# A mixture-of-experts layer in a fused kernel: 64 experts spread over seven pairs of heads instead of five, and their rows added to the tokens' rows in DRAM by accumulating indirect DMAs

### What is the reference?

```python
xn = layernorm(x)                                  # 1024 tokens, D = 256
x  = x + attention(xn) + experts(xn)               # layer 1; the two terms don't depend on each other
xn = layernorm(x)
x  = x + attention1(xn) + ffn1(xn)                 # layer 2

def attention(xn):                                 # 16 heads, gated, recurrent over the tokens
    ...                                            # q, k, v, s, g projections, two passes over 8 chunks of 128 tokens
    return (normalised(o) * gnw * silu(g)) @ Wo

def experts(xn):                                   # 64 experts, the best 8 for each token
    probs = softmax(xn @ gate_w.T)
    topk_w, topk_idx = top_k(probs, 8)
    combine = one_hot(topk_idx) * topk_w           # tokens x 64
    for e in range(64):
        h = silu(xn @ w13[e, :128].T) * (xn @ w13[e, 128:].T)
        out += combine[:, e] * (h @ w2[e].T)
```

### What was edited?

The 66 places of the experts' pipeline (64 experts and two to drain it) are now taken evenly from pair 1 up to the twelfth of the 16 steps of pair 7, so that 49 places lie in pairs 1 to 5, 10 in pair 6 and 7 in pair 7. A row of `xn_rows` gets longer: behind the 256 values of the token lie its 64 gate probabilities, so the gather of tokens also brings the weights (1280 instead of 1024 bytes a row); VectorE keeps the one weight of the expert in a small tile. The result leaves PSUM by two multiplications by that weight, one for each 96 rows, instead of one copy. The plain stores to `y_rows` are gone: two indirect DMAs from GpSimd add an expert's 2 x 96 rows to `y_sum`, which holds one row for each token (empty slots go to 192 spare rows of zeros). An add waits until the expert before has landed, and a result buffer is reused when its add has landed. `y_sum` is set to zero by plain DMAs in pair 0. When all adds have landed, one DMA of 1 MB brings `y_sum` back, and VectorE adds it to `acc` once, in the last pair, ahead of the last normalisation. The result gathers, the slot weights and the 64 weighted adds are gone.

```diff
-FIRST_EXPERT_PAIR, FIRST_COMBINE_PAIR = 1, 6
+FIRST_EXPERT_PAIR, LAST_EXPERT_TILE = 1, 12
+WX = D + E0
...
-    places = [(p, s) for p in range(FIRST_EXPERT_PAIR, FIRST_COMBINE_PAIR) for s in range(2 * TT)
-              if s not in ((0, 3) if p == FIRST_COMBINE_PAIR - 1 else (0, 3, 6))]
+    tiles = [(p, s) for p in range(FIRST_EXPERT_PAIR, NP) for s in range(2 * TT)]
+    tiles = tiles[1:len(tiles) - 2 * TT + LAST_EXPERT_TILE]
+    n = E0 + 2
+    places = [tiles[i * len(tiles) // n] for i in range(n)]
...
-    xn_rows = nc.dram_tensor("xn_rows", (T, D), F32, kind="Internal").ap()
-    y_rows = nc.dram_tensor("y_rows", (JUNK + 1, D), F32, kind="Internal").ap()
+    xn_rows = nc.dram_tensor("xn_rows", (T + CAP, WX), F32, kind="Internal").ap()
+    y_sum = nc.dram_tensor("y_sum", (T + CAP, D), F32, kind="Internal").ap()
...
 # SP
-                    if i is not None and i >= 2:
+                    if i is not None and 2 <= i < E0 + 2 - RING:
                         e = i - 2
-                        sp.wait_ge(s_ye, e + 2)
-                        rows = y_rows[e * CAP:(e + 1) * CAP, :]
-                        sp.dma_start(rows.rearrange("(h p) d -> p h d", h=2), y_sb[0:HC, e % 2, :, :]).then_inc(s_yst[e % 2], 16)
-                        if e + RING < E0:
-                            sp.wait_ge(s_we[e % RING], experts_loaded(e))
-                            sp.dma_start(wex[:, e % RING, :], w0[e + RING]).then_inc(s_we[e % RING], 16)
+                        sp.wait_ge(s_ys, e + 2)
+                        sp.wait_ge(s_we[e % RING], experts_loaded(e))
+                        sp.dma_start(wex[:, e % RING, :], w0[e + RING]).then_inc(s_we[e % RING], 16)
...
+            sp.dma_start(y_sum[0:T, :].rearrange("(p c) d -> p (c d)", p=P), zeros).then_inc(s_zero, 16)
...
+            sp.dma_start(xn_rows[0:T, D:WX].rearrange("(c p) e -> p c e", p=P), prob[:]).then_inc(s_probd, 16)
...
-            for i in range(4):
-                sp.wait_ge(s_yg[i], 16 * TOP0 * TT // 4)
+            sp.wait_ge(s_ys, 1 + E0)
+            for i in range(2):
+                sp.wait_ge(s_yst[i], 32 * (E0 // 2))
+            sp.dma_start(moe, y_sum[0:T, :].rearrange("(c p) d -> p c d", p=P)).then_inc(s_moe, 16)
...
 # GpSimd
             def gather_tokens(n):
                 if n >= RING:
                     pool.wait_ge(s_T, n - RING + 1)
+                    pool.wait_ge(s_keep, n - RING + 1)
...
-            def gather_results(t, k):
-                if t >= 2 and k % 4 == 0:
-                    pool.wait_ge(s_cadd, TOP0 * (t - 2) + k + 5)
-                g.indirect_dma_start(yg[:, t % 2, k, :], None, y_rows,
-                                     bass.IndirectOffsetOnAxis(ap=row_i[:, t, k:k + 1], axis=0)
-                                     ).then_inc(s_yg[2 * (t % 2) + k // 4], 16)
+            def add_results(n):
+
+                pool.wait_ge(s_ye, n + 2)
+                if n:
+                    pool.wait_ge(s_yst[(n - 1) % 2], 32 * ((n - 1) // 2 + 1))
+                for h in range(2):
+                    g.indirect_dma_start(y_sum, bass.IndirectOffsetOnAxis(ap=idx[0:HC, 2 * n + h:2 * n + h + 1], axis=0),
+                                         y_sb[0:HC, n % 2, h, :], None, compute_op=ALU.add).then_inc(s_yst[n % 2], 16)
...
                     if i is not None and i + RING - 1 < E0:
                         gather_tokens(i + RING - 1)
-                    if pair.combine and s == 0:
-                        for k in range(TOP0):
-                            gather_results(4 * (pair.off - FIRST_COMBINE_PAIR), k)
+                    if i is not None and i >= 2:
+                        add_results(i - 2)
...
 # VectorE
+            def keep_weights(n):
+                dve.wait_ge(s_T, n + 1)
+                V.tensor_copy(slot_w[0:HC, n % 4, :].unsqueeze(2), xg[0:HC, n % RING, :, D + n:D + n + 1]).then_inc(s_keep, 1)
+
             def expert_y(n):
                 dve.wait_ge(s_ys, n + 2)
-                dve.wait_ge(s_yst[n % 2], (n // 2 + 1) * 16)
-                V.tensor_copy(y_sb[0:HC, n % 2, :, :], YB[0:HC, :].rearrange("p (h d) -> p h d", h=2)).then_inc(s_ye, 1)
+                if n >= 2:
+                    dve.wait_ge(s_yst[n % 2], n // 2 * 32)
+                dve.wait_ge(s_keep, n + 1)
+                for h in range(2):
+                    last = V.tensor_scalar(y_sb[0:HC, n % 2, h, :], YB[0:HC, h * D:(h + 1) * D],
+                                           slot_w[0:HC, n % 4, h:h + 1], 0.5, ALU.mult, ALU.mult)
+                last.then_inc(s_ye, 1)
...
-                if pair.combine:
-                    dve.wait_ge(s_gD, pair.taken(pair.use("wo", 3))[1])
-                    add_results(TOP0, TOP0)
...
-                if pair.combine:
-                    add_results(2 * TOP0, 4)
...
                 if pair.last:
                     root_mean_square(pair, 1)
+                    dve.wait_ge(s_moe, 16)
+                    dve.wait_ge(s_gD, pair.taken(pair.use("wo", 3))[1])
+                    link(V.tensor_tensor(acc[:], acc[:], moe, ALU.add))
                     normalise(pair, 1)
```

More of the change, by code:

```diff
@@ L27 @@
 EP = E0 + 4
-FIRST_EXPERT_PAIR, FIRST_COMBINE_PAIR = 1, 6
+FIRST_EXPERT_PAIR, LAST_EXPERT_TILE = 1, 12
+WX = D + E0
 def expert_steps():
-    places = [(p, s) for p in range(FIRST_EXPERT_PAIR, FIRST_COMBINE_PAIR) for s in range(2 * TT)
-              if s not in ((0, 3) if p == FIRST_COMBINE_PAIR - 1 else (0, 3, 6))]
-    assert len(places) == E0 + 2
+    tiles = [(p, s) for p in range(FIRST_EXPERT_PAIR, NP) for s in range(2 * TT)]
+    tiles = tiles[1:len(tiles) - 2 * TT + LAST_EXPERT_TILE]
+    n = E0 + 2
+    places = [tiles[i * len(tiles) // n] for i in range(n)]
     return {place: i for i, place in enumerate(places)}
@@ L79, in __init__ @@
         self.first, self.last = off == 0, off == NP - 1
-        self.experts = FIRST_EXPERT_PAIR <= off < FIRST_COMBINE_PAIR
-        self.combine = off >= FIRST_COMBINE_PAIR
+        self.experts = off >= FIRST_EXPERT_PAIR
     def step(self, s):
@@ L184, in build @@
         fits = sb0("fits", TT, E0)
-        row_i = sb0("row_i", TT, 8, dt=I32)
+        token_m = sb0("token_m", TT)
         over_p = sb0("over_p", 1)
@@ L209, in build @@
         sc16 = sb0("sc16", 16)
-        room = sb0("room", RING * (WROW + 2 * D))
+        room = sb0("room", RING * (WROW + 2 * WX))
+        slot_w = sb0("slot_w", 4, 2)
+        empty = sb0("empty", P)
+        spare = sb0("spare", P)
         wex = room[:, 0:RING * WROW].rearrange("p (r n) -> p r n", r=RING)
-        xg_room = room[:, RING * WROW:RING * (WROW + 2 * D)]
+        xg_room = room[:, RING * WROW:RING * (WROW + 2 * WX)]
         xg = xg_room.rearrange("p (r h d) -> p r h d", r=RING, h=2)
         xgT = sb0("xgT", 2, KD, CAP)
-        yg = room[:, 0:2 * TOP0 * D].rearrange("p (a b d) -> p a b d", a=2, b=TOP0)
+        moe = room[:, 0:TT * D].rearrange("p (c d) -> p c d", c=TT)
         eT = sb0("eT", T)
@@ L282, in build @@
             s_gfull s_gD s_gA s_e s_eb s_rT s_sc s_mask s_out s_okD s_oA s_st s_stc s_sub s_pv s_th s_ms s_pw s_on
-            s_att s_chosen s_rank s_slot s_xnd s_zero s_rowhot s_colhot s_list0 s_colid s_idx s_flag s_flagi
-            s_T s_Te s_gus s_sl s_hs s_ys s_ye s_cadd s_w8
+            s_att s_chosen s_rank s_slot s_xnd s_zero s_rowhot s_colhot s_list0 s_colid s_idx s_flag s_flagi s_prob s_probd s_keep s_moe
+            s_T s_Te s_gus s_sl s_hs s_ys s_ye s_w8
             s_qkv s_qkve s_qms s_qpw s_thw s_wvv s_t3 s_t3e s_rqk s_done s_gates s_tick s_wh s_wl s_xh s_xl
@@ L290, in build @@
          s_ms, s_pw, s_on, s_att, s_chosen, s_rank, s_slot, s_xnd, s_zero, s_rowhot, s_colhot, s_list0, s_colid, s_idx,
-         s_flag, s_flagi, s_T, s_Te, s_gus, s_sl, s_hs, s_ys, s_ye, s_cadd, s_w8,
+         s_flag, s_flagi, s_prob, s_probd, s_keep, s_moe, s_T, s_Te, s_gus, s_sl, s_hs, s_ys, s_ye, s_w8,
          s_qkv, s_qkve, s_qms, s_qpw, s_thw, s_wvv, s_t3, s_t3e, s_rqk, s_done, s_gates, s_tick, s_wh, s_wl, s_xh, s_xl,
@@ L297, in build @@
         s_yst = [sem(f"s_yst{i}") for i in range(2)]
-        s_yg = [sem(f"s_yg{i}") for i in range(4)]
         s_bx = [sem(f"s_bx{i}") for i in range(RX)]
@@ L324, in _ @@
             sp.dma_start(gate1_sb[:], gate1).then_inc(s_gate[1], 16)
-            sp.wait_ge(s_c, 5)
-            sp.dma_start(y_rows[JUNK:JUNK + 1, :], pbd[0:1, 0, :, :].rearrange("p a b -> p (a b)")).then_inc(s_zero, 16)
             sp.wait_ge(s_xn, TT)
-            sp.dma_start(xn_rows.rearrange("(c p) d -> p c d", p=P), xn[:]).then_inc(s_xnd, 16)
+            sp.dma_start(xn_rows[0:T, 0:D].rearrange("(c p) d -> p c d", p=P), xn[:]).then_inc(s_xnd, 16)
             for e in range(RING):
@@ L350, in body @@
                     i = pair.step(s)
-                    if i is not None and i >= 2:
+                    if i is not None and 2 <= i < E0 + 2 - RING:
                         e = i - 2
-                        sp.wait_ge(s_ye, e + 2)
```

(69 more changed lines are left out.)

### Where does the old version spend its time?

One profiled execution on the slowest core, in us unless ns is written; L12 is line 12 of the kernel. 1 busy time (PEld: TensorE's weight loads), 2 busy tenths in 40 slices (PEclk: granted clock), 3 DMA queues, 4 the chain that ended last, 5 costly groups with the idle time before them and its releaser, 6 DMA issues.

```text
span 1103.9 us, 16510 instructions
## 1 busy us (share of the span) xinstructions
PE 955.6 (87%) x5540; PEld 818.4 (74%) x5540; DVE 693.6 (63%) x1413; ACT 390.4 (35%) x1135; POOL 413.9 (37%) x387
## 2 busy tenths in 40 slices
PE   3878798999899999989998997787659689999997
PEld 3656686888798788968887875565448578887786
DVE  5778666545554554466455566666466867655687
ACT  2334421443243234324432431330325545553221
POOL 3100540343145024404531075375120576662770
PEclk9988988999999899999999998998868689999999
DMA  5000130562165036405531332122056146685441
GB/s 194 34 1 11 40 90 1 147 185 84 33 185 174 26 92 187 137 1 161 181 103 33 101 116 70 45 71 74 0 211 262 52 144 181 183 150 120 141 141 39
DMA packets 63333, 115.91 MB, mean 105 GB/s; under 512 B 9489, under 2 KB 36242, under 8 KB 63250
## 3 DMA queue, kind: packets, MB, share of 16 engines
q1 hardware_dynamic: 47890, 77.06, 21.4%
q0 software_dynamic: 15360, 37.77, 13.5%
HBM read 88.57 MB, written 26.22 MB: 104 GB/s over the span
## 4 chain that ended last, share of the span: by engine, by line
PE 68%; DVE 18%; issue 5%; ACT 4%; DMA 2%; POOL 2%; DVEq 0%; POOLq 0%; ACTq 0%
PE bank L620 13%; PE bank L674 8%; PE bank L707 6%; PE bank L682 5%; PE bank L1013 5%; PE bank L730 4%; PE bank L870 3%; PE bank L1026 3%; PE bank L772 2%; PE bank L845 2%; PE bank L696 2%; DVE pbd L1549 2%; PE bank L775 2%; PE bank L848 2%; PE bank L851 2%
## 5 line engine op out<-in xcount | busy, mean ns | idle before, releaser
L485 POOL DMA_INDIRECT room<-xn_rows,idx x128 | 120.0, 938 | 352.1 <-PE bank L664 296.8
L568 POOL DMA_INDIRECT xn<-xn_rows,row_of x80 | 86.2, 1078 | 42.8 <-PE bank L1003 28.6
L674 PE MATMUL bank<-xgT,room 128*128 128x192 f32 x512 | 97.2, 335 | 0.0
L674 PEld LDWEIGHTS bank<-xgT,room 128*128 128x128 f32 x512 | 90.0, 196 | 5.1
L1484 DVE TENSOR_TENSOR masked<-bank,causal 128x256 f32<-128x256 f32 x128 | 53.5, 420 | 60.4 <-PE bank L730 60.0
L492 POOL DMA_INDIRECT room<-y_rows,row_i x64 | 64.9, 1015 | 35.6 <-issue 20.8
L1162 ACT ACTIVATE th<-bank 128x512 f32<-128x512 f32 x32 | 19.1, 598 | 156.3 <-PE bank L620 156.3
L1013 PE MATMUL bank<-wres,room 128*128 x320 | 67.7, 335 | 5.6 <-ACT room L1260 5.6
L1440 DVE COPY y_sb<-bank 96x512 f32<-96x512 f32 x64 | 43.9, 687 | 41.0 <-PE bank L682 41.0
L682 PE MATMUL bank<-room,hT_s 128*96 128x256 f32 x256 | 67.2, 386 | 0.3 <-DVE hT_s L1435 0.3
L845 PE MATMUL bank<-v_sb,masked 128*128 128x128 f32 x256 | 50.9, 286 | 19.1 <-DVE masked L1484 13.6
(11 more groups left out here) (297 smaller groups left out, 2549.5 us busy)
## 6 DMA issues: line engine op xcount, KB each, us to landing
room<-in_w SPq DMA_DIRECT2D x64, 384.0 KB, 3.8
y_rows<-y_sb SPq DMA_DIRECT2D x64, 192.0 KB, 2.2
wres<-in_w SPq DMA_DIRECT2D x4, 2560.0 KB, 19.6
y_rows<-room SPq DMA_DIRECT2D x80, 128.0 KB, 2.7
wvg_sb<-in_wvg SPq DMA_DIRECT2D x8, 512.0 KB, 5.9
wqks_sb<-in_wqks SPq DMA_DIRECT2D x8, 384.0 KB, 5.7
wst<-in_wsw SPq DMA_DIRECT2D x8, 384.0 KB, 3.2
xn_rows<-xn SPq DMA_DIRECT2D x2, 1024.0 KB, 11.6
```

What stands on the lines that cost most here:

```text
L485: g.indirect_dma_start(xg[0:HC, n % RING, h, :], None, xn_rows, bass.IndirectOffsetOnAxis(ap=idx[0:HC, 2 * n + h:2 * n + h + 1], axis=0)). ...
L568: g.indirect_dma_start(bx[:, n % RX, :], None, xn_rows1, bass.IndirectOffsetOnAxis(ap=row_of[:, n:n + 1], axis=0)).then_inc(s_bx[n % RX], 16)
L674: last = mm(GU[:, gu * CAP:(gu + 1) * CAP], wex[:, n % RING, w:w + P], xgT[:, n % 2, k, :], start=k == 0, stop=k == KD - 1)
```

### What were the times without the change?

| what | value |
|---|---|
| time, median of 3 runs | 1099.83 us (1094.55 to 1112.63) |
| the profiled execution | 1105.66 us, its span 1103.9 us |
| busy, share of the span | PE 87%, DVE 63%, POOL 37%, ACT 35% |
| chain that ended last | PE 68%, DVE 18%, issue 5%, ACT 4%, DMA 2%, POOL 2% |
| token gathers, POOL, line 485 | 128, mean 938 ns each |
| result gathers, POOL, line 492 | 64, mean 1015 ns each |
| weighted adds, DVE, line 1501 | 64, 128 x 256, mean 555 ns each |
| result copies out of PSUM, DVE, line 1440 | 64, 96 x 512, mean 687 ns each |
| slot weights, DVE, lines 1473 to 1475 | 3 x 8, means 711, 826 and 688 ns |
| a DMA of 1 MB from DRAM into `acc` | 5.8 us to landing |

### What happened to the run time?

Change in run time: +3.2%.

| | before | after |
|---|---|---|
| median beside each other | 1105.59 us (1094.55 to 1112.63) | 1133.47 us (1125.92 to 1134.34) |
| the profiled execution, its span | 1105.66 us, 1103.9 us | 1125.92 us, 1124.2 us |
| busy: PE, DVE, POOL | 87%, 63%, 37% | 84%, 59%, 49% |

The changed kernel takes 1.0318 of the time before, 95% interval 1.0248 to 1.0388: slower by about 28 us by the medians, where 27 less 5 us of gain were forecast. The ratio counts fast runs alone and leaves out the two slowest of the four before, so it stands above the medians' 1.025.

The account below looks back on a forecast made before the run. TensorE bounds the expert pairs; in the pairs that combine, VectorE's weighted adds hold it up, with a lower clock. 1100 less 27 for the stalls plus 5 for the tail gives 1078 us, range 1058 to 1112.

Parts of the forecast that it names:

- 27 less 5 us of gain: Whole kernel: 27 us gained from stalls, 5 us lost at the tail, 1100 to 1078 us.
- That TensorE's idle time in the last two pairs can be used: Pairs 6 and 7: without the 64 adds, 34 us TensorE idle shrinks to about 12; gain 25 to 30 us.
- That GpSimd has room and the middle absorbs the rest: Four indirect DMAs take about 4.9 us per expert, one every 5.5 us; buffers and each pair's middle absorb landings.
- The way to the other side: Adds land after about 8 us, weight splits come some 10 us late in seven pairs: 1145 us; over 2% slower 0.21.
- The tail: After the last expert: add landing, 1 MB load (5.8 us), one addition (2.3 us); 3 to 6 us not hidden.
- VectorE's second multiplication: For each expert, VectorE pays two multiplications in place of one copy, inside its slack; no size given.

### Why was the prediction wrong?

**The main cause.** The change made the kernel 28 us slower (1105.59 to 1133.47) because it put 128 accumulating DMAs, and waits for their landing, into GpSimd's in-order stream, ahead of a power of 128 x 16 numbers that VectorE needs in the middle of every pair. (Each of the seven pairs has a first pass, a middle with projections and the output product, and a second pass; the experts ride in the two passes.) VectorE waited up to 9.7 us for the power, 44.6 us in seven pairs, TensorE waited 35.5 us for what VectorE then did late (6.7 us before), and the middles, which hold no expert, grew from 254.5 to 289.9 us. With that one instruction issued two steps earlier, and nothing else changed, the kernel took 1099.41 us, and the middles 258.4 us. With the power made late in the kernel before, by idle work on GpSimd of 17.3 us in each of five pairs, that kernel went from 1106.03 to 1121.72 us.

**That TensorE's idle time in the last two pairs can be used: right.** The prediction had pairs 1 to 5 lose some 37 us of expert work, pairs 6 and 7 take it up in time in which TensorE stood idle, and the kernel gain 25 to 30 us, because VectorE's weighted adds no longer stand ahead of `gT` and of the masks that TensorE waits for. TensorE's waits for these, before and after:

```profile
PE bank L845 <- DVE masked L1484: 13.6, 12, 4.3
PE bank L620 <- DVE gT L1571: 12.4, 7, 5.0
...
PE bank L621 <- DVE gT L1550: 5.4, 6, 0.9
PE bank L844 <- DVE masked L1480: 2.4, 4, 1.0
```

With GpSimd's lateness taken away on both counts (the power earlier, and two sums in place of one so that no add waits for the one just before) pairs 1 to 5 took 44.5 us less than before and pairs 6 and 7 15.1 us more, and TensorE's idle time in the last two pairs fell from 32.8 to 15.7 us, where 12 us were forecast. That kernel took 1079.39 us, 0.9783 of the time before; the forecast was 1078 us. The gain was there, and the changed kernel gave it back in the middles. That the two times lie within 2 us is in part luck: this kernel has a second sum to load and add, pairs 1 to 5 lost more than forecast (256 matmuls of TensorE fewer, at 16 an expert sixteen experts, where the prediction said some fifteen), and the idle time of the last two pairs fell by less.

**That GpSimd has room and the middle absorbs the rest: the step that failed.** The prediction let GpSimd issue the four indirect DMAs of an expert in about 4.9 us, priced by the gather's 0.94 us, where an expert comes every 5.5 us, and let "buffers and the middle of each pair" absorb the landings at no cost. An accumulating DMA took 1.46 us to issue, so that with the gaps of 0.30 us an expert costs 2 x 1.76 + 2 x 1.26 = 6.0 us, where five experts come within a first pass of 26.1 us in pair 3, one each 5.2 us. On top of that the pass holds two weight splits and the power, and GpSimd waited 30.2 us in all for landings. The middle could not absorb the backlog, because GpSimd itself owes the power there: in pair 3 it was done at 355.6 us before, 12.6 us ahead of its use, and ran from 363.4 to 366.8 us after. The prediction did not ask what GpSimd owes in the middle. Both parts of the backlog count: without the waits (two sums alone) VectorE still waited 29.3 us for the power. No run had the accumulating DMAs at a lower price of issuing, so the share of that price by itself is not shown.

**The way to the other side: the right engine, by another path.** The prediction's rival was an accumulating DMA that lands only after about 8 us, so that GpSimd falls behind and its weight splits reach TensorE some 10 us late in each pair, and the time is 1145 us. That GpSimd falls behind was right, and the time came nearer to this rival than to the forecast. But the landing took 3.4 us, near the gather's 3.0, TensorE's waits for the splits were 9.2 us in all (5.7 and 3.5), and what came late was the power. Still the waits of an add for the add before mattered: with two sums alone the kernel took 1104.39 us, 29 us less, because GpSimd's 30.2 us of such waits carry its backlog from one second pass into the next first pass. VectorE's waits for a free result buffer, 36.9 us in the changed kernel, went with them; how much of the 29 us is theirs is not shown, but with the power alone moved they stayed (34.8 us) and the kernel still took 1099.41 us. The Trainium skill says in "DMA: Bandwidth & Descriptors", section "Rules for kernel authors", that an accumulate reads its destination and writes it later, so another write in between is lost, and that one waits for the earlier DMA's semaphore; no run here shows a lost addition, but the wait that this rule asks for is the one that the second sum removes. The two edits overlap (34 and 29 us alone, 54 us together), as is to be expected where both shorten the time by which the same power is late.

**The tail: smaller than forecast, and by another way.** 3 to 6 us were forecast for the last add's landing, the load of 1 MB and the addition. From the last matmul of pair 7's second pass to the output product's transposes it took 7.5 us before (790.6 to 798.1) and 9.6 us after (810.9 to 820.5), 2.1 us more. The load was not waited for. But the addition on VectorE ran just as GpSimd's last power began, and that power took 4.92 us, against 2.93 us before:

```profile
812.76 2.29 DVE L1570 TENSOR_TENSOR acc<-acc,room 128x2048 f32<-128x2048 f32 x1
...
812.93 4.92 POOL L544 TENSOR_TENSOR pw<-ss,neg_half 128x16 f32<-128x16 f32 x1 [7.44 <-DVE ss L1466]
...
792.58 2.93 POOL L543 TENSOR_TENSOR pw<-ss,neg_half 128x16 f32<-128x16 f32 x1 [21.83 <-DVE ss L1461]
```

The last line is the kernel before. As far as the traces show, the addition cost its 2 us through the power that VectorE takes next.

**VectorE's second multiplication: inside its slack, as far as it shows.** Two of 0.475 us replace one copy of 0.687 us, for 64 experts 17 us more, while VectorE's busy time fell from 63% to 59% of the span. No run takes the second multiplication away, so its price by itself is not shown.

### What carries over to other kernels?

When work moves to an engine that seemed idle, list everything that engine still owes to others in its own program order, with the time at which each is wanted, and not only its busy share or its rate against the producer: here 49% of busy time on GpSimd cost 28 us through one instruction of about 3 us. Small results that others wait for go ahead of bulk issuing in the stream. A chain of accumulations into one target makes each wait for the last landing; with a second target an add waits only for the one two before, for the price of one more load and add. Here the two measures together brought about the gain that was forecast (0.9783 of the time before).

### What did the runs show of the hardware?

GpSimd took 1.46 us to issue an accumulating indirect DMA of 96 rows of 1 KB out of SBUF, and 0.96 us in the same stretch for a gather of 96 rows of 1.25 KB, though they landed in 3.4 and 3.0 us. Whether the accumulation or the direction (a scatter, where the other is a gather) makes the difference is not shown: no run has a scatter that does not accumulate. The Trainium skill, "DMA: Bandwidth & Descriptors", section "SWDGE vs HWDGE vs iDMA", states that an accumulate during a DMA is to be had only from GpSimd's software path; no run here tries another. GpSimd's queue took 26624 packets, where it took 15360 before.

GpSimd's own arithmetic looks longer right behind the accumulating DMAs, the power 3.44 us against 2.95 before and the scaling of `wo_sb` 1.54 against 1.05, but the records overlap: the power's begins before that of the DMA ahead of it ends.

```profile
362.42 1.45 POOL L508 DMA_INDIRECT y_sum<-y_sb,idx  x1 [0.30 <-issue]
363.40 3.44 POOL L476 TENSOR_TENSOR pw<-ss,neg_half 128x16 f32<-128x16 f32 x1
```

From the end of the DMA (363.87) to its own (366.84) the power takes 2.97 us, as before, and the scaling of `wo_sb` 1.07 us in the same way. The power behind the last second pass is another matter: it took 4.92 us in both profiled runs in which VectorE began a 2.29 us addition of two SBUF tiles within 0.2 us ahead of it (the changed kernel, and the one with the power moved), and 2.93 or 2.94 us in the four others.

When TensorE stood still for 9.16 us in pair 3's middle, its mean granted clock over that middle was 0.85 against 0.91 before; with the power moved it was 0.95 over the same middle. Behind the stall, from 372.3 to 378.0 us, it was 0.50, the lower level (1.2 GHz), and from 385.6 to 392.6 us, with the engine at work again, 1.00, the upper one (2.4 GHz).
